# One full fp32 product in place of three passes over split operands

**Profile.** The page is one execution under the profiler, slowest core; times in us unless marked ns, Lnnn a source line. Parts: engine busy times, 40 slices in busy tenths (PEclk is TensorE's granted clock), DMA queues, the critical chain, the costliest instruction groups (busy, mean ns, idle before and its releaser), DMA issues.

```text
span 571.0 us, 16153 instructions
## 1 busy us (share of the span) xinstructions
PE 503.6 (88%) x5286; PEld 392.9 (69%) x5286; DVE 410.6 (72%) x1613; ACT 356.6 (62%) x1068; POOL 274.1 (48%) x350
## 2 busy tenths in 40 slices
PE   3769569998899999999999999999999879899970
PEld 3447458786677777767777677777777767788860
DVE  4778447884787864788845878785876857988863
ACT  5436247665487865796845877745878538566640
POOL 7465606512076660384730666510878424126735
PEclk9959879998999999999999999999999989999995
DMA  8542655323478722686604686306777202234442
GB/s 270 208 141 71 196 161 171 94 68 109 119 195 216 191 61 55 174 212 169 170 10 106 178 216 171 105 6 160 200 205 206 81 24 88 79 109 116 140 121 78
DMA packets 113777, 77.79 MB, mean 136 GB/s; under 512 B 9744, under 2 KB 110208, under 8 KB 113696
## 3 DMA queue, kind: packets, MB, share of 16 engines
q1 hardware_dynamic: 109600, 68.37, 42.7%
q0 software_dynamic: 4096, 8.40, 5.3%
HBM read 42.62 MB, written 34.11 MB: 134 GB/s over the span
## 4 chain that ended last, share of the span: by engine, by line
PE 56%; DVE 16%; issue 9%; DMA 6%; POOL 6%; ACT 6%; SPq 1%; POOLq 0%; DVEq 0%; ACTq 0%
PE av_banks L1738 7%; PE bank L1747 6%; PE bank L1710 5%; PE bank L1701 5%; POOL xs L584 4%; PE bank L1458 4%; PE bank L1460 3%; PE bank L1459 3%; PE bank L1576 2%; PE bank L1561 2%; PE bank L1564 2%; PE bank L1562 2%; DMA wide<-skew 2%; DMA skew<-es 2%; PE bank L1618 2%
## 5 line engine op out<-in xcount | busy, mean ns | idle before, releaser
L651 POOL TENSOR_TENSOR work<-work,rsum 128x384 f32<-128x384 f32 x128 | 103.3, 828 | 134.8 <-DVE rsum L1291 133.2
L898 ACT ACTIVATE work<-work,nmx 128x192 f32<-128x192 f32 x256 | 113.4, 445 | 32.4 <-DVE nmx L1307 29.8
L611 POOL DMA_INDIRECT wide<-ys,idx x64 | 62.0, 969 | 52.6 <-PE bank L1564 22.3
L1307 DVE CUSTOM_DVE_ANT_0 work<-bank,wide 128x192 f32<-128x192 f32 x256 | 76.3, 353 | 9.7 <-issue 9.1
L1738 PE MATMUL av_banks<-work,vt 64*64 64x128 f32 (+1 forms) x2048 | 72.1, 256 | 2.1 <-ACT qt L884 0.6
L1738 PEld LDWEIGHTS av_banks<-work,vt 64*64 64x64 f32 x2048 | 54.6, 132 | 24.0 <-issue 17.7
L1287 DVE COPY work<-bank 128x384 f32<-128x384 f32 x128 | 65.0, 550 | 1.1 <-PE bank L1710 1.1
L1710 PE MATMUL bank<-ident,work 128*128 128x128 f32 x384 | 57.6, 282 | 1.2 <-DVE work L1287 0.5
L797 ACT ACTIVATE work<-bank 128x256 f32<-128x256 f32 x99 | 38.1, 385 | 32.8 <-PE bank L1564 27.6
L1701 PE MATMUL bank<-kt,qt 64*64 64x192 f32 x1024 | 55.0, 330 | 2.0 <-DVE qt L1231 0.9
L1154 DVE TENSOR_TENSOR work<-bank,work 128x256 f32<-128x256 f32 x99 | 41.4, 418 | 19.7 <-ACT work L797 18.1
(11 more groups left out here) (247 smaller groups left out, 1179.6 us busy)
## 6 DMA issues: line engine op xcount, KB each, us to landing
wide<-skew SPq DMA_DIRECT2D x64, 384.0 KB
skew<-es SPq DMA_DIRECT2D x128, 128.0 KB
es<-xs SPq DMA_DIRECT2D x47, 128.0 KB
ys<-work SPq DMA_DIRECT2D x47, 128.0 KB
xs<-work SPq DMA_DIRECT2D x1, 1984.0 KB, 7.4
xs<-work SPq DMA_DIRECT2D x2, 960.0 KB, 6.5
skew<-kt SPq DMA_DIRECT2D x4, 384.0 KB, 2.8
x<-in_L_attn_X SPq DMA_DIRECT2D x4, 256.0 KB, 3.8
```

Of the source, the lines that this page charges most:

```text
L611: nc.gpsimd.indirect_dma_start(out=dst, out_offset=None, in_=ys[SEGS[r][2]], in_offset=bass.IndirectOffsetOnAxis(ap=idx[:, k, b:b + 1], ax ...
L651: nc.gpsimd.tensor_tensor(pn_s[p % 4].rearrange("p (h c) -> p h c", h=2), ex_s[p % 4].rearrange("p (h c) -> p h c", h=2), ri, ALU.mult).th ...
L898: nc.scalar.activation(ex_s[n // 2 % 4][:, WIN * (i % 2):WIN * (i % 2) + WIN], lg_s[n % 8], ACT.Exp, bias=nmx[:, n:n + 1], scale=-1.0, acc ...
L1307: v.tensor_tensor_reduce(out=lg_s[n % 8], in0=bank[(2 * s + i % 2) % SCORE_BANKS][:, 256 * (i // 2):256 * (i // 2) + WIN], in1=wide[:, s % ...
```

**Old kernel.**

| what | value |
|---|---|
| median of 3 runs | 571.62 us (570.69 to 572.28) |
| profiled execution | span 571.0 us |
| PE (matmul) busy | 503.6 us, 88%, 5286 instructions |
| PEld (weight load) busy | 392.9 us, 69% |
| DVE busy | 410.6 us, 72%, 1613 instructions |
| ACT busy | 356.6 us, 62%, 1068 instructions |
| POOL busy | 274.1 us, 48% |
| chain that ended last | PE 56%, DVE 16%, issue 9%, DMA 6%, POOL 6%, ACT 6% |

**Task.**

```python
x = x + 0.5 * moe(layernorm(x))        # 8 experts, top 2, D=128, M=256
x = x + attention(layernorm(x))        # 16 heads of 64, band of 128 keys
x = x + 0.5 * moe(layernorm(x))        # same weights as the first

# moe: softmax router, the two best weights normalised
gate   = silu(x @ W_gate[e] + b_gate[e])
hidden = gate * (x @ W_up[e] + b_up[e])
out   += weight[e] * (hidden @ W_out[e] + b_out[e])

# attention
Q, K, V = X @ Wq + bq, X @ Wk, X @ Wv
R = (X @ Wr + br)                      # 10 band inputs per head
logits = Q @ K.T / 8 + bias + einsum(R, b_nd)   # 0 <= t - p < 128
out = softmax(logits) @ V @ Wproj + bproj
```

**Modification.** Each operand is kept once, as fp32, and each of these products is one matmul in fp32. With the low parts go their subtractions, the round trip of the gate and up biases through DRAM, the staging of the output, projection and band-input weights (now loaded straight into place) and the tripling of the bias product's 32 rows to 96. The band product of `e_mm` stays as it is. In `tiles` the second tile's `gate_up` moves ahead of `hidden_turn`, and the tiles of hidden^T move out of `rs` into a buffer of their own.

```diff
-        w_all = sb("w_all", [P, E, WS], F32R)      # WS = 1536
-        qkv_hi, qkv_lo = sb("qkv_hi", [P, 3, H * DQ], F32R), sb("qkv_lo", [P, 3, H * DQ], F32R)
+        w_all = sb("w_all", [P, E, WS])            # WS = 768
+        qkv_w, r_w = sb("qkv_w", [P, 3, H * DQ]), sb("r_w", [P, 4, P])
...
# ScalarE
-            def xt_hi(m): ...   def hidden_hi(m): ...   def y_lo(m): ...
+            def xt_copy(m): ...   def ht_copy(m): ...
# VectorE
-            def xt_lo(m):
-                v.tensor_tensor(xtl[:, m % 2, 0:P * k], bank[3][:, 0:P * k], xth[:, m % 2, 0:P * k].bitcast(F32),
-                                ALU.subtract).then_inc(xtl_ready, 1)
-            def hidden_lo(m): ...
             def y_out(m):
-                v.tensor_tensor(ys_s[:, m % 2, 0:k, :], acc[...][:, :, 0:P], yl_s[:, 0:k, :], ALU.add)
+                v.tensor_copy(ys_s[:, m % 2, 0:k, :], acc[:, 0:P * k].rearrange("p (k c) -> p k c", k=k))
# TensorE
-            def three(out_ap, w_hi, w_lo, m_hi, m_lo):
-                mm(out_ap, w_hi, m_hi, start=True, stop=False)
-                mm(out_ap, w_lo, m_hi, start=False, stop=False)
-                return mm(out_ap, w_hi, m_lo, start=False, stop=True)
...
             def gate_up(m, i):
-                mm(o, hi, weights(n, 0, 512), start=True, stop=False)
-                mm(o, hi, weights(n, 512, 512), start=False, stop=False)
-                pe.wait_ge(xtl_ready, m + 1)
-                mm(o, lo, weights(n, 0, 512), start=False, stop=True).then_inc(gu_full, 1)
+                mm(bank[n % GU_BUFS][:, :], xts[:, m % 2, P * i:P * i + P], weights(n, 0, 512), start=True, stop=True).then_inc(gu_full, 1)
...
             def out_rows(m):
-                    mm(o, hh[0], weights(n, 1024, 256), start=True, stop=False)
-                    mm(oh_, hl[0], weights(n, 1024, 128), start=False, stop=False)
-                    mm(oh_, hl[1], weights(n, 1280, 128), start=False, stop=False)
-                    ins = mm(o, hh[1], weights(n, 1280, 256), start=False, stop=True)
+                    for c in range(2):
+                        ins = mm(acc[:, P * i:P * i + P], hts[:, m % 2, M * i + P * c:M * i + P * c + P],
+                                 weights(n, 512 + P * c, P), start=(c == 0), stop=(c == 1))
...
             def tiles(run, m):
+                if m < end and PAIRS[m][2] == 2:
+                    gate_up(m, 1)
                 if first <= m - 1 < end:
                     hidden_turn(m - 1)
-                if m < end and PAIRS[m][2] == 2:
-                    gate_up(m, 1)
...
             def qk(g, i):
-                three(bank[i % 4][:, :], qkv_hi[:, a, c:c + P], qkv_lo[:, a, c:c + P], xh[:, :], xl[:, :])
+                mm(bank[i % 4][:, :], qkv_w[:, a, c:c + P], xT[:, :], start=True, stop=True)
             def r_mm(g, q):
-                three(ptb[q % 2][:, :], r_hi[:, q, :], r_lo[:, q, :], xh[:, :], xl[:, :])
+                mm(ptb[q % 2][:, :], r_w[:, q, :], xT[:, :], start=True, stop=True)
             def values(g, j):
-                three(v_bank[j % 4][:, :], xh[:, t:t + P], xl[:, t:t + P], qkv_hi[:, 2, c:c + 512], qkv_lo[:, 2, c:c + 512])
+                mm(v_bank[j % 4][:, :], xT[:, t:t + P], qkv_w[:, 2, c:c + 512], start=True, stop=True)
```

More of the change, by code:

```diff
@@ L54 @@
 HALF, WIN = 64, 192
+GU_BUFS, HD_BUFS = 3, 4
 BAND_OF = (0, 3, 1, 2)
@@ L74 @@
 RUN1, RUN2 = (0, P0[2]), (P0[2], P0[5])
-WS = 1536
+WS = 768
 FOLD_BANK = (4, 0, 1, 2, 6, 3, 4, 0)
@@ L85 @@
 PX_IDX, PX_TE = 13, 17
-BQUAD_ROWS = 3 * 4 * E
+BQUAD_ROWS = 4 * E
 W_AT = (8, 10, 15, 17)
@@ L186, in tiles_before, with pair_of @@
     return T0[PAIRS[m][0]] + PAIRS[m][1] if m < len(PAIRS) else NTILE
+def pair_of(n):
+    return [m for m in range(len(PAIRS)) if tiles_before(m) <= n < tiles_before(m + 1)][0]
 def stored_before(m, slot):
@@ L252, in macaron @@
         sg_s = [work[:, 256 * i:256 * i + 256] for i in range(3)]
[L253 to L257, removed]
+        hd_s = [work[:, 768 + 256 * i:1024 + 256 * i] for i in range(HD_BUFS)]
+        ys_s = work[:, 2304:2816].rearrange("p (s k d) -> p s k d", s=2, k=2)
         gb = wide_all[:, 4 * 4 * WIN:].rearrange("p (b k d) -> p b k d", b=NBLK, k=2)
@@ L331, in flat @@
             return t.rearrange("p a b -> p (a b)")
[L333 to L355, removed]
         s_x = [sem(f"x_loaded{q}") for q in range(4)]
@@ L366, in macaron @@
             sem(n) for n in ("zeroed", "const_ready", "negs_ready", "iota_ready", "part_link"))
[L367 to L372, removed]
+        b_hi, b_lo, kv_zeroed = sem("band_rows_hi"), sem("band_rows_lo"), sem("kv_zeroed")
+        bq_scaled, s_bo = sem("bq_scaled"), sem("bo_loaded")
+        folded, gu_ready = sem("folded"), sem("gu_ready")
         rt_full, rt_ready = sem("rt_full"), sem("rt_ready")
@@ L376, in macaron @@
         turned, xT_done, routed = sem("turned"), sem("xT_done"), sem("routed")
-        stats_done, mv_ready, var_ready, nmr_ready, xn_ready, xh_ready = (
-            sem(n) for n in ("stats_done", "mv_ready", "var_ready", "nmr_ready", "xn_ready", "xh_ready"))
+        stats_done, mv_ready, var_ready, nmr_ready, xn_ready = (
+            sem(n) for n in ("stats_done", "mv_ready", "var_ready", "nmr_ready", "xn_ready"))
         rt_link, ex_ready = sem("rt_link"), sem("ex_ready")
@@ L383, in macaron @@
         xin_full = [sem(f"xin_full{i}") for i in range(4)]
-        xt_full, xth_ready, xtl_ready, gu_full, sg_ready, hd_ready, ht_full, hh_ready, hl_ready, y_full, yl_ready, ys_ready = (
-            sem(n) for n in ("xt_full", "xth_ready", "xtl_ready", "gu_full", "silu_ready", "hidden_ready", "ht_full",
-                             "hidden_hi_ready", "hidden_lo_ready", "y_full", "y_lo_ready", "ys_ready"))
+        xt_full, xts_ready, gu_full, sg_ready, hd_ready, ht_full, hts_ready, y_full, ys_ready = (
+            sem(n) for n in ("xt_full", "xts_ready", "gu_full", "silu_ready", "hidden_ready", "ht_full", "hts_ready", "y_full", "ys_ready"))
         ystored = [sem(f"ys_stored{i}") for i in range(2)]
@@ L448, in load_r @@
                     sp.dma_start(raw_bias[BQ:BR, :], bq.rearrange("(a p) -> a p", p=P)).then_inc(s_bias, 16)
-                for i in range(3):
-                    at = 4 * E * i + E * k
-                    sp.dma_start(raw_bo[at:at + E, D * k:D * k + D], bo).then_inc(s_bo, 16)
+                sp.dma_start(b_quad[E * k:E * k + E, D * k:D * k + D], bo).then_inc(s_bo, 16)
                 row, c0, c1 = STACK[k]
@@ L516, in _ @@
                                  wx[4 * i:4 * i + 4].rearrange("e d m -> d e m")).then_inc(s_gu[i], 16)
-            sp.dma_start(raw_bgu[:, 0:256], bg).then_inc(s_bb, 16)
-            sp.dma_start(raw_bgu[:, 256:512], bu).then_inc(s_bb, 16)
             sp.wait_ge(zeroed, 1)
             fill(0)
[L521 to L525, removed]
             fill(1)
-            sp.wait_ge(brow_stored, 32)
-            for i in range(2):
-                sp.dma_start(w_all[P - 1:P, :, 512 * i:512 * i + 512].bitcast(F32), brow[i].unsqueeze(0)).then_inc(bias_rows, 16)
+            for a, bx in ((0, bg), (1, bu)):
+                sp.dma_start(w_all[P - 1:P, :, M * a:M * a + M], bx.unsqueeze(0)).then_inc(s_bb, 16)
+            for c in range(2):
+                sp.dma_start(w_all[:, :, 512 + P * c:512 + P * c + P], wo[:, P * c:P * c + P, :].rearrange("e p d -> p e d")).then_inc(s_wo, 16)
             rows(RUN1)
@@ L679, in _ @@
             nc.gpsimd.memset(raw_bias[:, :], 0.0).then_inc(zeroed, 1)
-            nc.gpsimd.memset(raw_r, 0.0).then_inc(zeroed, 1)
+            nc.gpsimd.memset(r_w[:, :, :], 0.0).then_inc(zeroed, 1)
             nc.gpsimd.memset(raw_b, 0.0).then_inc(zeroed, 1)
[L682 to L687, removed]
+            nc.gpsimd.memset(b_quad[:, :], 0.0).then_inc(zeroed, 1)
             scatter_all(0)
@@ L696, in _ @@
                 gather_one(0, i // 2, i % 2)
-                if i < 6:
-                    split(f"qkv{i}")
-            pool.wait_ge(split_lo, lo_count("b"))
+            pool.wait_ge(b_lo, 1)
             pool.wait_ge(s_neg, 64)
             pool.wait_ge(misc_done, USE["bias",] + 1)
-            pool.wait_ge(bb_ready, 1)
             nc.gpsimd.memset(kt[:, :, 0:P], 0.0).then_inc(kv_zeroed, 1)
@@ L736, in _, with gu_copy @@
         def _(act):
[L737 to L740, removed]
+            def gu_copy(e):
+                act.wait_ge(folded, e + 1)
+                nc.scalar.activation(w_all[0:P - 1, e, 0:512], bank[FOLD_BANK[e]][0:P - 1, :], ACT.Copy).then_inc(gu_ready, 1)
             def normalise(name, blocks=range(NBLK)):
@@ L764, in normalise, with ht_copy @@
                 ins.then_inc(xn_ready, 1)
+            def ht_copy(m):
+                k = PAIRS[m][2]
+                act.wait_ge(ht_full, m + 1)
+                if m >= 2:
+                    act.wait_ge(y_full, m - 1)
+                nc.scalar.activation(hts[:, m % 2, 0:M * k], ptb[m % 2][:, 0:M * k], ACT.Copy).then_inc(hts_ready, 1)
             def x_route(k):
```

(154 more changed lines are left out.)

76 lines of the change are left out of this document (19 added, 57 removed).

**Effect.** Slower: a run takes 3.8% more time than it did.

The changed kernel took 593.28 us (median of 4 runs, 590.4 to 596.92), beside 571.65 us for the kernel before: 1.0381 times as long, 95% interval 1.0336 to 1.0427. The profiled execution has a span of 595.2 us, 24.2 us more than the one before.

A forecast was written before the change was run, and what follows sets the result against it. TensorE was taken to set the pace: 19 us for q, k, v and band inputs, 14 expert layers, 5 bias, 1 output, together 39 us, less 8, 5 and 2 us of relief, net about +24: 596 us, range 586 to 605.

The forecast's parts named there:

- The price of a product: Products of 512 columns, attention and expert layers: 0.86 us in full fp32 against 0.69 us for three passes, about 0.17 us more each.
- The rival: 512-column products: fed back to back, a full one costs only the three passes' 0.69 us; 566 us; faster given 0.04.
- the 33 us: Growth in 512-column products: 19 us for q, k, v and band inputs, 14 us in the expert layers.
- q, k, v and the band inputs: Attention's 64 q and k, 32 v and 16 band-input products: 112 x 0.17 = 19 us more, nearly all on the path.
- The 5 us: Projections' starts, where the band products waited for VectorE: 5 us given back.
- The output product: Expert layers, 128 columns, two per tile: 0.25 us each in full fp32, even with four short passes; adds 1 us.
- The bias product: Bias products, 8 of them: from one pass, 0.23 us, to 0.86 us, 8 x 0.63 = 5 us more.
- What was given back: VectorE, ScalarE and GpSimd freed of subtractions and copies: 8 us in expert runs, 5 at projections' starts, 2 before the first run.
- the first 15 tiles: Expert layers: of 99 tiles these run while TensorE waits for scattered rows, so only 84 x 0.17 = 14 us is added.

**Why the prediction was right, and which of its terms were mis-sized.**

The forecast was 596 us (586 to 605) and the measured time 593.3 us. The main cause of the growth is TensorE's own longer work. With the full products alone put into the kernel before, and every copy, subtraction and load left as it was, the time went from 571.7 to 595.3 us; the whole change gave 593.3 us. The price of a product held. The closeness of the sum is partly luck: half or more of what was given back did not come from the freed engines that the prediction named, and a cost of about 3 us was left out.

**The price of a product: right.** It was read from a prologue product that ran in full fp32 in the kernel before: 0.86 us to the next start, against 0.23 us for each of three fp32r passes. The new gate and up products show the same in a stretch at full clock (timeline of PE in the changed kernel; L1419 is gate and up, L1429 the transposes of the hidden values, L1441 the output product):

```profile
508.67 0.60 PE L1429 MATMUL bank<-ident,work 128*128 128x128 f32 x4
509.10 1.06 PE L1441 MATMUL av_banks<-w_all,hts 128*128 x8
510.00 1.02 PE L1419 MATMUL bank<-w_all,xts 128*128 x2
510.86 0.38 PE L1411 MATMUL av_banks<-ident,es 128*128 128x128 f32 x2
```

From 510.00 to 510.86 is 0.86 us. The rival, by which a product fed back to back would cost no more than the three passes and the kernel take 566 us, falls with this. (Its time was also added up wrongly: 596 less the 33 us that it takes away is 563 us.) The Trainium skill, "FP8 and Floating Point Precision", section "TensorE Precision Notes", counts a true fp32 product as four passes through the array. The trace shows two records of about 0.43 us, each nearly two fp32r passes long, and so agrees roughly: 4 x 0.23 = 0.92 us, estimated from the trace's fp32r pass, against 0.86 us.

**q, k, v and the band inputs: the price right, the relief not found.** The forecast was 112 x 0.17 = 19 us, less 5 us of waits for VectorE at the projections' starts. With those products alone made full the kernel took 587.1 us, 15.4 us over before. In the changed kernel the stretch from the first to the last score product grew from 289.9 to 305.4 us. The products in it number 91 (7 of the first group's v, and 28 for each of the three later groups), and 91 x 0.17 = 15.5 us. That the two agree so closely is chance: the same stretch grew by 12.2 us in the kernel with these products alone made full, and by 14.8 us in one with all products full and all splitting kept. The 5 us did not show. Attention kept its 289.6 us when the low parts of the activations were left out with three passes kept, and from the first projection to the first score the changed kernel took 20.2 us, as did the kernel with full products and all splitting kept.

**The output product: even, as foreseen.** It was put at 1 us more in all. A pair's eight records advance the timeline by 0.90 us (509.10 to 510.00) where the eight short passes took 0.92 us (48.89 to 49.81 in before).

**The bias product: mis-sized.** The forecast priced its 8 at 0.86 us each. The first fence is the changed kernel, where this product runs over 32 rows (L1383). The second is the kernel with full products and all splitting kept, where it runs over 96 (L1521; L1591 is the output product, L1560 gate and up, L1549 the turning of the next rows):

```profile
119.24 1.06 PE L1441 MATMUL av_banks<-w_all,hts 128*128 x8
120.22 1.12 PE L1383 MATMUL bank<-b_quad,wt 32*128 32x512 f32 x2
121.27 1.12 PE L1419 MATMUL bank<-w_all,xts 128*128 x2
122.24 0.38 PE L1411 MATMUL av_banks<-ident,es 128*128 128x128 f32 x2
```

```profile
108.51 1.05 PE L1591 MATMUL av_banks<-w_all,rs 128*128 x8
109.40 1.02 PE L1521 MATMUL bank<-b_quad,wt 96*128 96x512 f32 x2
110.26 1.02 PE L1560 MATMUL bank<-w_all,xth 128*128 x2
111.12 0.38 PE L1549 MATMUL av_banks<-ident,es 128*128 128x128 f32 x2
```

Over 96 rows the product advances the timeline by the forecast 0.86 us, and so does the one behind it. Over 32 rows it advances it by 1.05 us, the product behind it by 0.97 us, and the output products ahead of it by 0.98 instead of 0.89 us. From the first line to the last that is 3.00 against 2.61 us: 0.39 us for each, 8 x 0.39 = 3.1 us, which the change brought on itself by no longer tripling the 32 rows to 96.

**What was given back: the size near, the giver only in part right.** This step gave 15 of 39 us back to the freed engines: 8 us in the expert runs, 5 us at the projections' starts, 2 us ahead of the first run. The whole came out at 39 - 22 = 17 us, or about 20 us when the 3.1 us of the bias product are counted as cost. But with full products and all splitting kept, with no engine freed, the estimated 39 us had already turned into 23.6 us (595.3 us), and into 28.3 us where the gate and up products wait for the low part (601.0 us, against 572.7 us for before on that chip). So 11 to 15 us were absorbed in some other way, which the prediction put at nothing beyond the first 15 tiles. In the 601.0 us kernel TensorE's idle time is 61.1 us against 67.4 us in before, and at the first projections the full clock gives back about 1.6 us; no run places the rest.

Dropping the splitting, with the new loads and order, then brought 2.0 us (595.3 to 593.3 us; their intervals overlap) or, against the kernel with that wait, 7.7 us, of which 1 us is a difference between chips. The 3.1 us that the 32 rows cost are hidden in both. So the freed engines are worth 5 to 10 us beside the full products, an estimate, where 15 us were forecast. That too small an absorption, too large a relief and the unpriced rows add up to nearly the right time is luck.

With three passes the same kind of relief was somewhat larger: leaving out the low parts of the activations alone gave 559.0 us, 12.7 us under before. That the relief depends on what TensorE does meanwhile is therefore likely, but its interval of 8 to 17 us does not set it clear of 5 to 10 us. In the last 53 us ahead of the first projection TensorE was without work for 4.3 us in the kernel before; in the changed kernel it was for 1.0 us of the last 56 us.

What cost the 12.7 us was not the pass's wait for its low operand. With the subtractions made and the expert layers' passes reading the high part without that wait, the kernel took 572.0 us, the same as before. It was the time of VectorE and ScalarE, or banks released later; which of the two stays open. About 1.8 us of the gain lay between the first projection and the first score, where the granted clock was 1.00 in place of 0.91. Nor did the new order of the second tile's gate and up product matter: put back, the changed kernel took 593.1 us.

**What to carry to other kernels.**

Three fp32r passes over split operands beat one full fp32 product on TensorE here, 0.69 against 0.86 us for 512 columns, and with all of their splitting the kernel is still 22 us faster. Where TensorE sets the pace, as in attention, that 0.17 us a product arrives nearly whole (12.2 to 15.5 of 15.5 us), whatever the other engines save; in the expert layers about half of it or more was absorbed. Price the splitting apart from the passes, by a kernel that does one of the two alone: the low-part work cost 12.7 us beside three passes and an estimated 5 to 10 us beside the full product. When such a change also alters the rows of a product, compare that product by itself: going from 96 to 32 rows cost 0.39 us each time.

**What was unexpected of the hardware.**

The product over 32 rows advances the timeline by 1.05 us where the same product over 96 rows takes 0.86 us, and the ones ahead of it and behind it are stretched by 0.1 us each. Both kernels make it in full fp32 between products over 128 rows, so the rows are what differs. As an fp32r pass over 96 rows, in the kernel before, it advanced the timeline by 0.24 us, no more than a 128-row pass. The Trainium skill, "TensorEngine Tiling (Array Packing)", section "Key Properties", says that a change of the tiling mode drains TensorE. The stretched neighbours fit that; how much of the 0.39 us is such a drain no run tells.

The first projections ran cheaper after the change than the price of a product says. Busy time, and in the last three numbers the granted clock, DMA share and GB/s, of the stretch from the first projection to the first score, before and then after:

```profile
136.30:155.90 19.60, 18.03 (x68) 13.33 (x68) 11.46 (x17) 9.73 (x16) 1.98 (x2) 0.91 0.46 136
```

```profile
140.00:160.20 20.20, 19.65 (x48) 8.46 (x48) 11.66 (x17) 9.40 (x15) 1.98 (x2) 1.00 0.47 134
```

The 21 products there should have added 21 x 0.17 = 3.6 us and added 0.6. In before the granted clock of the stretch was 0.91: in its first 3.3 us most passes are 0.43 us apart, which is the 1.2 GHz level, and then 0.23 us. TensorE had been idle 1.02 us shortly before; in the changed kernel that wait was 0.60 us, and the clock 1.00 (2.4 GHz) throughout (timeline of PE, before and after):

```profile
135.75 0.38 PE L1594 MATMUL av_banks<-w_all,rs 128*128 x1 [1.02 <-DVE work L1167]
...
136.31 0.52 PE L1458 MATMUL bank<-xh,qkv_hi 128*128 128x512 f32 x1
...
137.05 0.63 PE L1460 MATMUL bank<-xl,qkv_hi 128*128 128x512 f32 x1
137.48 0.63 PE L1458 MATMUL bank<-xh,qkv_hi 128*128 128x512 f32 x1
...
139.95 0.39 PE L1458 MATMUL bank<-xh,qkv_hi 128*128 128x512 f32 x1
```

```profile
139.52 0.71 PE L1441 MATMUL av_banks<-w_all,hts 128*128 x4 [0.60 <-DVE work L1076]
140.06 4.46 PE L1478 MATMUL bank<-xT,qkv_w 128*128 128x512 f32 x10
```

The first nine passes take 3.64 us (136.31 to 139.95), where nine at 0.23 us are 2.07: that is 1.6 us of the 3.0 us that did not appear. TensorE's idle time in the stretch is another 1.0 us (1.57 to 0.55 us).
